# A fused cross-attention and feed-forward kernel: the last feed-forward step is done in two halves of 256 columns

## The chip, the cores and the metric

The kernel runs on one core of a Trainium2 chip. The metric is the time of one execution on the device, in microseconds (us); less is better. A core has TensorE (matrix products), VectorE, ScalarE and GpSimd (elementwise work, each with its own queue of instructions) and SyncE, which here issues all DMA transfers. In the views they are PE, DVE, ACT, POOL and SP.

## The reference

The input x has 32 sequences of 128 rows of 512 columns, and there is a context of 32 x 128 x 128. The layer computes attention and then a feed-forward block, each on a layer norm of x and each added back:

```python
def _mx_dequant(t):        # blocks of 32 along the last dimension
    max_abs = jnp.max(jnp.abs(blocks), axis=-1)
    scales = jnp.maximum(max_abs / _FP8_MAX, _EPS)
    q = (blocks / scales[..., None]).astype(jnp.float8_e4m3fn).astype(jnp.float32)
    return (q * scales[..., None]).reshape(rows, feat)

def _mx_linear(x2d, w):
    return _mx_dequant(x2d) @ _mx_dequant(w).T

gate = _mx_linear(x2d, gate_w)          # 512 -> 2048
up = _mx_linear(x2d, up_w)              # 512 -> 2048
h = jax.nn.silu(gate) * up
out = _mx_linear(h, down_w)             # 2048 -> 512

x = x + _L0_xattn_ref(_layernorm(x), ctx_512, ctx_512, q_norm_w, k_norm_w, w_out)
x = x + _L0_ffn_ref(_layernorm(x), gate_w, up_w, down_w)
```

So h is rounded, in blocks of 32 columns with one scale each, to an 8-bit float and multiplied back before the down product. The attention has 16 heads of 32 columns with 4 key and value heads, rotary embedding and a causal mask.

## The kernel before

**Tiling.** A tile is one sequence: 128 rows on the 128 partitions. The feed-forward of a tile is done in four steps of 512 of the 2048 hidden columns, so there are 32 x 4 = 128 steps (`STEPS`). An attention unit (one key and value head of a sequence) goes with each step, 16 steps ahead (`LEAD`), so in the last steps only feed-forward work is left.

**Order.** Every engine has a function `step(b, c)` that is called for each step; the step's number is b + c. `drive` writes out the first 8 steps, runs a loop for the middle, and writes out the last 32 and some more, in which what has no work left is skipped (`ffn_live(b, c)` says whether step b + c exists). The order on each engine is that of the code; the engines wait for each other by semaphores, written `ge(engine, semaphore, value)`. Each product is made of three matmuls on 16-bit parts (`three`, L644 to L648: high x high, high x low, low x high), for each of four blocks of 128 (`KT`).

**One feed-forward step**, in the order of its data, with the names and lines that the change touches:

- PE: gate product, 12 matmuls of 512 columns into the PSUM bank `bk_gate`; then up product, 12 matmuls into `bk_up` (L596 to L599).
- ACT: tanh of the gate (L725). DVE: `th` = scaled gate (L1017).
- DVE: `hh32` = up x th (L1024), largest magnitude of each block of 32 into `hmax_ps`, which lies in the first 16 columns of `bk_up` (L1026), the block scales `hm` (L1045) and their inverses `hinv` (L1047).
- POOL: `yq` = hh32 x hinv (L858). ACT: magnitude into `bk_ht` (L708). DVE: two operations that round (L997, L999). POOL: `hd` = yq x hm (L843).
- ACT: high 16-bit part of hd into `hdp` (L737). POOL: low part (L848). `hdp` holds 512 high and then 512 low columns, and there is one of it.
- SP: one transposing transfer of `hdp`, eight blocks of 128 x 128, into `hpart[step % 2]` (L494 to L500).
- PE: down product, 12 matmuls of 512 columns that add up in `bk_acc` over the four steps of a tile (L633 to L642); it stands in the code of the step two later.
- After the tile's fourth step, DVE adds the residual (L991) and SP writes the tile out (L479).

The parts from L708 on stand in the code of the next step (`ffn_live(b, c - 1)`), the down product two steps on.

```python
ge(pe, hpart_in[c % 2], turned(b, c - 2))
tile = hpart[c % 2]
for n in range(KT):
    last = three(bk_acc[:], tile[:, n, :], tile[:, KT + n, :], down_t[:, 0, KT * j + n, :],
                 down_t[:, 1, KT * j + n, :], j == 0 and n == 0, j == J - 1 and n == KT - 1)
```

Of the kernel before, what the change touches and what calls it, by code (L numbers as in the profile page):

```python
# [49 lines left out]
def bass_xattn_ffn(nc, x, ctx_in, q_norm_w, k_norm_w, w_out, gate_w, up_w, down_w,  # L50
# [23 lines left out]
    with ExitStack() as stack:  # L74
# [228 lines left out]
        hd_ready = sem("hd_ready")  # L303
        hpart_in = [sem("hpart_in0"), sem("hpart_in1")]
        hhi_ready = sem("hhi_ready")
        hlo_ready = sem("hlo_ready")
# [3 lines left out]

        block = stack.enter_context(nc.Block())


# [116 lines left out]
        def _(sp):  # L430
# [4 lines left out]
            def step(b, c):  # L435
# [57 lines left out]

                if ffn_live(b, c - 1):  # L494
                    ge(sp, hlo_ready, b + c)
                    sp.sem_inc(sp_waited, 1)
                    ge(sp, d_done, b + c - 2)
                    sp.sem_inc(sp_waited, 1)
                    sp.dma_start_transpose(hpart[(c - 1) % 2], hdp.rearrange("p w n -> p (w n)")
                                           ).then_inc(hpart_in[(c - 1) % 2], 16)  # L500
# [72 lines left out]
        def _(pe):  # L573
            def step(b, c):
# [10 lines left out]
                if ffn_live(b, c):  # L585
                    j, rows = c % J, xq[(c // 4) % 2]
                    if j == 0:
                        ge(pe, xq_in[(c // 4) % 2], dma_count(b, c))
                    cols = slice(j * 512, (j + 1) * 512)
                    ge(pe, ga_ready, b + c)  # L590
                    for k in range(KT):
                        last = three(bk_gate[:], rows[:, k, :], rows[:, KT + k, :], gate_t[:, 0, k, cols],
                                     gate_t[:, 1, k, cols], k == 0, k == KT - 1)
                    last.then_inc(g_ready, 1)
                    ge(pe, hst, 2 * b + 2 * c)
                    for k in range(KT):  # L596
                        last = three(bk_up[:], rows[:, k, :], rows[:, KT + k, :], up_t[:, 0, k, cols],
                                     up_t[:, 1, k, cols], k == 0, k == KT - 1)
                    last.then_inc(u_ready, 1)  # L599

# [92 lines left out]
        def _(act):  # L693
            def step(b, c):
# [9 lines left out]

                if ffn_live(b, c - 1):
# [27 lines left out]

                if ffn_live(b, c - 1):
# [93 lines left out]
        def _(pool):  # L828
            def step(b, c):
# [9 lines left out]

                if ffn_live(b, c - 1):  # L840
# [5 lines left out]
                if ffn_live(b, c - 1):  # L846
                    ge(pool, hhi_ready, b + c)
                    nc.gpsimd.tensor_tensor(hdp[:, 1, :], hd, hdp[:, 0, :], ALU.subtract).then_inc(hlo_ready, 1)  # L848
# [5 lines left out]

                if ffn_live(b, c):
# [95 lines left out]
        def _(v):  # L951
# [19 lines left out]
            def rest(b, c):  # L971
# [21 lines left out]

                if ffn_live(b, c - 1):
# [23 lines left out]

                if ffn_live(b, c):
                    ge(v, ga_ready, b + c + 1)  # L1020
# [20 lines left out]

                if ffn_live(b, c):
                    ge(v, hst, 2 * b + 2 * c + 1)
# [261 lines left out]
```

## Time and profile before

| | |
|---|---|
| median of three runs | 1358.58 us (1357.57 to 1358.91) |
| the profiled execution | 1357.95 us |
| its span, first to last instruction | 1356.2 us |
| its mean granted TensorE clock | 0.961 |
| TensorE busy | 1225.8 us (90%) |
| VectorE busy | 1111.4 us (82%) |
| GpSimd busy | 1038.9 us (77%) |
| ScalarE busy | 757.2 us (56%) |

The profile is of one execution; its span is 1.75 us less than its time. Busy shares add up what an engine did over the whole span. The granted clock is the share of TensorE's full 2.4 GHz that the chip let through. The timeline names each instruction with its start; in brackets stands how long its engine had been idle before it, and what ended that. The end of a matmul is modelled: two that follow each other overlap in the rows, and how fast they really follow is read from their starts.

### The profile page before, as it was taken

The page shows a single profiled execution, that of the slowest core. Times are in us where ns is not written, and L with a number is a line of the kernel's source. Part 1 is how long each engine was busy: PE and PEld are TensorE (multiplying, and loading weights), DVE is VectorE, ACT ScalarE, POOL GpSimd, SP SyncE. Part 2 cuts the span into 40 slices and gives each one's busy share as a digit, 9 for nine tenths or more (in the row PEclk, how much of TensorE's full clock was granted, in tenths as well). Part 3 has the DMA queues.
Part 4 walks back from the last instruction along what each step waited for, and adds up shares of the span by engine and source line. Part 5 has one row for each costly group of instructions (what it writes and reads, how often), then busy time and mean ns, then how long its engine had stood idle before and what let it go on. Part 6 is the DMA issues. An engine that isn't in the chain of part 4 may idle for free.

```text
span 1356.2 us, 26045 instructions
## 1 busy us (share of the span) xinstructions
PE 1225.8 (90%) x7296; PEld 602.6 (44%) x7296; DVE 1111.4 (82%) x2203; ACT 757.2 (56%) x1585; POOL 1038.9 (77%) x966
## 2 busy tenths in 40 slices
PE   0454549999999999999999999999999999999997
PEld 0233324444444444444444444444444444444442
DVE  7999778888888888888888888888888888876553
ACT  1667774565665666555555555556556556543221
POOL 3878996887888888887888888888888878765552
PEclk9975769999999999999999999999999999999998
DMA  9845744667666566655566566655666666663222
GB/s 315 308 112 131 170 94 90 122 129 139 132 134 129 128 127 128 134 128 129 130 136 129 127 124 134 129 127 129 137 133 133 130 116 133 128 127 79 62 55 55
DMA packets 467286, 177.40 MB, mean 131 GB/s; under 512 B 431904, under 2 KB 436384, under 8 KB 466208
## 3 DMA queue, kind: packets, MB, share of 16 engines
q1 hardware_dynamic: 467232, 176.77, 58.9%
q8 instruction: 23, 0.38, 0.1%
q14 instruction: 31, 0.25, 0.1%
HBM read 55.05 MB, written 16.78 MB: 53 GB/s over the span
## 4 chain that ended last, share of the span: by engine, by line
PE 67%; DVE 11%; POOL 9%; issue 7%; ACT 3%; DMA 2%; POOLq 0%; DVEq 0%; ACTq 0%; SPq 0%
PE bk_acc L646 6%; PE bk_gate L646 6%; PE bk_up L648 6%; PE bk_up L646 6%; PE bk_gate L647 6%; PE bk_up L647 6%; PE bk_gate L648 6%; PE bk_acc L648 6%; PE bk_acc L647 6%; DVE area L1138 2%; PE bk_row L646 2%; PE bk_row L647 2%; PE bk_row L648 2%; PE bk_s L618 2%; POOL area L843 2%
## 5 line engine op out<-in xcount | busy, mean ns | idle before, releaser
L708 ACT ACTIVATE bk_ht<-area 128x512 f32<-128x512 f32 x128 | 77.0, 602 | 291.6 <-POOL area L858 291.6
L848 POOL TENSOR_TENSOR area<-area 128x512 f16<-128x512 f32 x128 | 148.1, 1157 | 100.1 <-ACT area L737 100.1
L843 POOL TENSOR_TENSOR area<-area 128x512 f32<-128x512 f32 x128 | 135.6, 1059 | 110.4 <-DVE area L999 110.3
L646 PE MATMUL bk_acc<-down_t,area 128*128 128x512 f16 x512 | 195.0, 381 | 6.7 <-DMA area<-area 6.7
L646 PE MATMUL bk_gate<-gate_t,area 128*128 128x512 f16 x512 | 194.6, 380 | 1.6 <-DMA area<-area 0.9
L647 PE MATMUL bk_acc<-down_t,area 128*128 128x512 f16 x512 | 194.8, 380 | 0.0
L648 PE MATMUL bk_acc<-down_t,area 128*128 128x512 f16 x512 | 194.8, 380 | 0.0
L647 PE MATMUL bk_gate<-gate_t,area 128*128 128x512 f16 x512 | 194.6, 380 | 0.0
L648 PE MATMUL bk_gate<-gate_t,area 128*128 128x512 f16 x512 | 194.5, 380 | 0.0
L646 PE MATMUL bk_up<-up_t,area 128*128 128x512 f16 x512 | 194.0, 379 | 0.0
L647 PE MATMUL bk_up<-up_t,area 128*128 128x512 f16 x512 | 194.0, 379 | 0.0
L648 PE MATMUL bk_up<-up_t,area 128*128 128x512 f16 x512 | 194.0, 379 | 0.0
L718 ACT ACTIVATE area<-area 128x128 f32<-128x128 f32 x512 | 162.5, 388 | 30.9 <-DVE area L969 30.8
L852 POOL TENSOR_TENSOR area<-area 128x512 f16<-128x512 f32 x128 | 170.2, 1329 | 8.0 <-ACT area L731 8.0
L858 POOL TENSOR_TENSOR area<-area 128x512 f32<-128x512 f32 x128 | 142.2, 1111 | 20.8 <-DVE area L1047 20.8
L737 ACT ACTIVATE area<-area 128x512 f16<-128x512 f32 x128 | 80.6, 630 | 130.0 <-POOL area L843 127.6
L997 DVE SCALAR_TENSOR_TENSOR area<-bk_ht,area 128x512 f32<-128x512 f32 x128 | 87.7, 685 | 69.5 <-ACT bk_ht L708 69.4
L1024 DVE SCALAR_TENSOR_TENSOR area<-bk_up,area 128x512 f32<-128x512 f32 x128 | 88.5, 691 | 34.1 <-PE bk_up L648 18.5
L1017 DVE SCALAR_TENSOR_TENSOR area<-area,bk_gate 128x512 f32<-128x512 f32 x128 | 87.0, 680 | 26.0 <-ACT area L725 25.9
L725 ACT ACTIVATE area<-bk_gate,fac 128x512 f32<-128x512 f32 x128 | 85.7, 670 | 24.2 <-PE bk_gate L648 24.1
L963 DVE SCALAR_TENSOR_TENSOR area<-bk_s,fac,mask 128x512 f32<-128x512 f32 x128 | 93.6, 731 | 3.8 <-issue 3.4
L731 ACT ACTIVATE area<-area 128x512 f16<-128x512 f32 x128 | 80.2, 626 | 28.3 <-DMA area<-area 26.0
(187 smaller groups left out, 2759.1 us busy)
## 6 DMA issues: line engine op xcount, KB each, us to landing
area<-in_x_dram SPq DMA_DIRECT2D x64, 256.0 KB, 3.0
area<-area SPq DMA_TRANSPOSE x576, 3.1
x_scratch<-area SPq DMA_DIRECT2D x32, 256.0 KB, 2.2
area<-x_scratch SPq DMA_DIRECT2D x32, 256.0 KB, 3.0
out_dram<-area SPq DMA_DIRECT2D x32, 256.0 KB, 2.2
gate_t<-in_L_ffn_gate_w_dram SPq DMA_DIRECT2D x4, 1024.0 KB, 9.5
up_t<-in_L_ffn_up_w_dram SPq DMA_DIRECT2D x1, 4096.0 KB, 19.2
down_t<-in_L_ffn_down_w_dram SPq DMA_DIRECT2D x1, 4096.0 KB, 21.1
```

Of the source, the lines that this page charges most:

```text
L646: pe.matmul(dst, lhs_hi, rhs_hi, start=start, stop=False)
L647: pe.matmul(dst, lhs_hi, rhs_lo, start=False, stop=False)
L648: return pe.matmul(dst, lhs_lo, rhs_hi, start=False, stop=stop)
L718: last = nc.scalar.activation(sm[kc % 2][:, n, :], sm[kc % 2][:, n, :], ACT.Exp, bias=nmax[kc % 2][:, n:n + 1])
L843: nc.gpsimd.tensor_tensor(blocks(hd), blocks(yq[(c - 1) % 2]), spread(hm[(c - 1) % 2], NB), ALU.mult).then_inc(hd_ready, 1)
L848: nc.gpsimd.tensor_tensor(hdp[:, 1, :], hd, hdp[:, 0, :], ALU.subtract).then_inc(hlo_ready, 1)
L852: nc.gpsimd.tensor_tensor(pp[:, 1, :], sm[kc % 2].rearrange("p h t -> p (h t)"), pp[:, 0, :], ALU.subtract).then_inc(pl_ready, 1)
L858: nc.gpsimd.tensor_tensor(blocks(yq[c % 2]), blocks(hh32), spread(hinv[c % 2], NB), ALU.mult).then_inc(y_ready, 1)
L963: v.scalar_tensor_tensor(sm[kc % 2], bk_s[:].rearrange("p (h t) -> p h t", t=P), FS, mask[:].unsqueeze(1).broadcast_to([P, NR, P]), ALU.mu ...
L997: v.scalar_tensor_tensor(y, bk_ht[:], SNAP_FLOOR, y, ALU.max, ALU.add).then_inc(z_ready, 1)
L1017: v.scalar_tensor_tensor(th, th, 1.0, bk_gate[:], ALU.add, ALU.mult).then_inc(ga_ready, 1)
L1024: v.scalar_tensor_tensor(hh32, bk_up[:], H_SCALE, th, ALU.mult, ALU.mult).then_inc(h_ready, 1)
```

## The change

The step with number 127 (`final(b, c)`) is done in two halves of 256 columns, from the up product to the down product. All other steps, the gate product and the scaled gate of this one, and the residual stay.

- PE: 24 matmuls of 256 columns in place of 12 of 512; the first half into `bk_up`, the second into `bk_s`, the bank of the attention scores, which have no work left.
- DVE: the four operations up to the inverse scales are done for the first half and then for the second; the two that round likewise, on magnitudes in `bk_ht` and `bk_pt`.
- ACT and POOL: each operation once a half. Both have the two halves of an operation behind each other, and POOL has the two multiplications by `hm` ahead of the two low parts.
- `hdp` is laid out as 256 high and 256 low columns of the first half and then the same of the second, and SP issues two transposing transfers of four blocks each, with semaphores of their own (`hpart_last` is new).
- PE takes the blocks of the down product in the new layout (0 with 2, 1 with 3, then 4 with 6, 5 with 7) and waits for the second transfer ahead of its third block.

```diff
+        HALF = 256
+        last_up = (bk_up, bk_s)
+        last_abs = (bk_ht, bk_pt)
+        def final(b, c):
+            return isinstance(b, int) and b + c == STEPS - 1
+        def side(half):
+            return slice(half * HALF, (half + 1) * HALF)
+        def side_parts(half):
+            return hdp.rearrange("p w n -> p (w n)")[:, half * C:(half + 1) * C]
...
@@ SyncE
-                if ffn_live(b, c - 1):
+                if final(b, c - 1):
+                    for half in range(2):
+                        ge(sp, hlo_ready, STEPS + half)
+                        sp.sem_inc(sp_waited, 1)
+                        if half == 0:
+                            ge(sp, d_done, b + c - 2)
+                            sp.sem_inc(sp_waited, 1)
+                        sp.dma_start_transpose(hpart[(c - 1) % 2][:, half * KT:(half + 1) * KT, :], side_parts(half)
+                                               ).then_inc((hpart_in[(c - 1) % 2], hpart_last)[half], 16)
+
+                elif ffn_live(b, c - 1):
...
@@ TensorE
+                    if final(b, c):
+                        for half in range(2):
+                            cols = slice(j * 512 + half * HALF, j * 512 + (half + 1) * HALF)
+                            for k in range(KT):
+                                last = three(last_up[half][:, 0:HALF], rows[:, k, :], rows[:, KT + k, :],
+                                             up_t[:, 0, k, cols], up_t[:, 1, k, cols], k == 0, k == KT - 1)
+                            last.then_inc(u_ready, 1)
...
-                        last = three(bk_acc[:], tile[:, n, :], tile[:, KT + n, :], down_t[:, 0, KT * j + n, :],
+                        hi, lo = n, KT + n
+                        if final(b, c - 2):
+                            hi, lo = n + n // 2 * 2, n + n // 2 * 2 + 2
+                            if n == 2:
+                                ge(pe, hpart_last, 16)
+                        last = three(bk_acc[:], tile[:, hi, :], tile[:, lo, :], down_t[:, 0, KT * j + n, :],
...
@@ ScalarE
+                if final(b, c - 1):
+                    ge(act, q_ready, b + c - 1)
+                    for half in range(2):
+                        ge(act, y_ready, STEPS + half)
+                        nc.scalar.activation(last_abs[half][:, 0:HALF], yq[(c - 1) % 2][:, side(half)], ACT.Abs,
+                                             scale=SNAP).then_inc(a_ready, 1)
...
+                if final(b, c - 1):
+                    ge(act, hpart_in[c % 2], turned(b, c - 2))
+                    for half in range(2):
+                        ge(act, hd_ready, STEPS + half)
+                        nc.scalar.activation(side_parts(half)[:, 0:HALF], hd[:, side(half)], ACT.Copy
+                                             ).then_inc(hhi_ready, 1)
...
@@ GpSimd
+                if final(b, c - 1):
+                    ge(pool, hlo_ready, b + c - 1)
+                    for half in range(2):
+                        ge(pool, q_ready, STEPS + half)
+                        nc.gpsimd.tensor_tensor(blocks(hd[:, side(half)]), blocks(yq[(c - 1) % 2][:, side(half)]),
+                                                spread(hm[(c - 1) % 2][:, side_blocks(half)], NB // 2), ALU.mult
+                                                ).then_inc(hd_ready, 1)
+                    for half in range(2):
+                        ge(pool, hhi_ready, STEPS + half)
+                        nc.gpsimd.tensor_tensor(side_parts(half)[:, HALF:2 * HALF], hd[:, side(half)],
+                                                side_parts(half)[:, 0:HALF], ALU.subtract).then_inc(hlo_ready, 1)
...
+                if final(b, c):
+                    ge(pool, hd_ready, b + c - 1)
+                    for half in range(2):
+                        ge(pool, hinv_ready, STEPS + half)
+                        nc.gpsimd.tensor_tensor(blocks(yq[c % 2][:, side(half)]), blocks(hh32[:, side(half)]),
+                                                spread(hinv[c % 2][:, side_blocks(half)], NB // 2), ALU.mult
+                                                ).then_inc(y_ready, 1)
...
@@ VectorE
+                if final(b, c - 1):
+                    for half in range(2):
+                        y, a = yq[(c - 1) % 2][:, side(half)], last_abs[half][:, 0:HALF]
+                        ge(v, a_ready, STEPS + half)
+                        v.scalar_tensor_tensor(y, a, SNAP_FLOOR, y, ALU.max, ALU.add).then_inc(z_ready, 1)
+                        ge(v, z_ready, STEPS + half)
+                        v.scalar_tensor_tensor(y, a, SNAP_FLOOR, y, ALU.max, ALU.subtract).then_inc(q_ready, 1)
...
+                if final(b, c):
+                    ge(v, ga_ready, STEPS)
+                    ge(v, y_ready, b + c)
+                    ge(v, hst, 2 * b + 2 * c)
+                    ge(v, hd_ready, b + c - 1)
+                    for half in range(2):
+                        peaks = hmax_ps[:, side_blocks(half)]
+                        low, inv = hm[c % 2][:, side_blocks(half)], hinv[c % 2][:, side_blocks(half)]
+                        ge(v, u_ready, STEPS + half)
+                        v.scalar_tensor_tensor(hh32[:, side(half)], last_up[half][:, 0:HALF], H_SCALE,
+                                               th[:, side(half)], ALU.mult, ALU.mult).then_inc(h_ready, 1)
+                        ge(v, h_ready, STEPS + half)
+                        v.tensor_reduce(peaks, blocks(hh32[:, side(half)]), AX, ALU.max, apply_absolute_value=True
+                                        ).then_inc(hst, 1)
+                        ge(v, hst, 2 * b + 2 * c + 2 * half + 1)
+                        v.tensor_scalar(low, peaks, 1.0 / FP8_MAX, FFL, ALU.mult, ALU.max).then_inc(hst, 1)
+                        ge(v, hst, 2 * b + 2 * c + 2 * half + 2)
+                        v.reciprocal(inv, low).then_inc(hinv_ready, 1)
```

VectorE's queue from the scaled gate of step 127 to the end of the program, before:

```order
L1017 SCALAR_TENSOR_TENSOR area<-area,bk_gate 128x512 [waits th_ready]
L1024 SCALAR_TENSOR_TENSOR area<-bk_up,area 128x512 [waits y_ready,hst,u_ready,ga_ready]
L1026 TENSOR_REDUCE bk_up<-area 128x16 [waits h_ready]
L1045 TENSOR_SCALAR area<-bk_up,fac 128x16 [waits hd_ready,hst]
L1047 RECIPROCAL area<-area 128x16 [waits hst]
L997 SCALAR_TENSOR_TENSOR area<-bk_ht,area 128x512 [waits a_ready]
L999 SCALAR_TENSOR_TENSOR area<-bk_ht,area 128x512 [waits z_ready]
```

and the same queue now, behind the same scaled gate:

```order
L1112 SCALAR_TENSOR_TENSOR area<-bk_up,area 128x256 [waits hd_ready,hst,u_ready,y_ready,ga_ready]
L1115 TENSOR_REDUCE bk_up<-area 128x8 [waits h_ready]
L1118 TENSOR_SCALAR area<-bk_up,fac 128x8 [waits hst]
L1120 RECIPROCAL area<-area 128x8 [waits hst]
L1112 SCALAR_TENSOR_TENSOR area<-bk_s,area 128x256 [waits u_ready]
L1115 TENSOR_REDUCE bk_up<-area 128x8 [waits h_ready]
L1118 TENSOR_SCALAR area<-bk_up,fac 128x8 [waits hst]
L1120 RECIPROCAL area<-area 128x8 [waits hst]
L1074 SCALAR_TENSOR_TENSOR area<-bk_ht,area 128x256 [waits a_ready]
L1076 SCALAR_TENSOR_TENSOR area<-bk_ht,area 128x256 [waits z_ready]
L1074 SCALAR_TENSOR_TENSOR area<-bk_pt,area 128x256 [waits a_ready]
L1076 SCALAR_TENSOR_TENSOR area<-bk_pt,area 128x256 [waits z_ready]
```

Six operations have become twelve of half the width, and the first half's scaling is complete before the second half's begins.

GpSimd's queue at its end, before; the first two rows are the back-multiplication and the low part of step 126, the last three belong to step 127:

```order
L843 TENSOR_TENSOR area<-area 128x512 [waits hlo_ready,q_ready]
L848 TENSOR_TENSOR area<-area 128x512 [waits hhi_ready]
L858 TENSOR_TENSOR area<-area 128x512 [waits hd_ready,hinv_ready]
L843 TENSOR_TENSOR area<-area 128x512 [waits hlo_ready,q_ready]
L848 TENSOR_TENSOR area<-area 128x512 [waits hhi_ready]
```

and now:

```order
L911 TENSOR_TENSOR area<-area 128x512 [waits hlo_ready,q_ready]
L916 TENSOR_TENSOR area<-area 128x512 [waits hhi_ready]
L927 TENSOR_TENSOR area<-area 128x256 [waits hinv_ready,hd_ready]
L927 TENSOR_TENSOR area<-area 128x256 [waits hinv_ready]
L900 TENSOR_TENSOR area<-area 128x256 [waits q_ready,hlo_ready]
L900 TENSOR_TENSOR area<-area 128x256 [waits q_ready]
L905 TENSOR_TENSOR area<-area 128x256 [waits hhi_ready] x2
```

The low part of the first half stands behind the back-multiplication of the second.

## Rows read from the trace of the kernel before

**Rows 1.** The page's first part: busy us, share of the span, instructions.

```profile
PE 1225.8 (90%) x7296; PEld 602.6 (44%) x7296; DVE 1111.4 (82%) x2203; ACT 757.2 (56%) x1585; POOL 1038.9 (77%) x966
```

**Rows 2.** Timeline: start, us, engine, instruction, [idle before, releaser]; last step, other engines.

```profile
1334.44 0.69 DVE L1017 SCALAR_TENSOR_TENSOR area<-area,bk_gate 128x512 f32<-128x512 f32 x1 [0.65 <-ACT area L725]
...
1335.65 1.16 POOL L848 TENSOR_TENSOR area<-area 128x512 f16<-128x512 f32 x1 [0.74 <-ACT area L737]
...
1336.36 0.69 DVE L1024 SCALAR_TENSOR_TENSOR area<-bk_up,area 128x512 f32<-128x512 f32 x1 [1.24 <-PE bk_up L648]
...
1338.09 0.25 DVE L1047 RECIPROCAL area<-area 128x16 f32<-128x16 f32 x1
...
1338.42 1.05 POOL L858 TENSOR_TENSOR area<-area 128x512 f32<-128x512 f32 x1 [1.62 <-DVE area L1047]
...
1339.50 0.60 ACT L708 ACTIVATE bk_ht<-area 128x512 f32<-128x512 f32 x1 [3.93 <-POOL area L858]
...
1340.86 0.69 DVE L999 SCALAR_TENSOR_TENSOR area<-bk_ht,area 128x512 f32<-128x512 f32 x1
...
1341.63 1.05 POOL L843 TENSOR_TENSOR area<-area 128x512 f32<-128x512 f32 x1 [2.16 <-DVE area L999]
...
1342.71 0.63 ACT L737 ACTIVATE area<-area 128x512 f16<-128x512 f32 x1 [2.61 <-POOL area L843]
1343.42 1.15 POOL L848 TENSOR_TENSOR area<-area 128x512 f16<-128x512 f32 x1 [0.74 <-ACT area L737]
```

**Rows 3.** The chain that ended last, in order of time: start us, us, what.

```profile
1344.72 3.02 DMA area<-area
```

**Rows 4.** Timeline of TensorE's last products and the residual behind them.

```profile
1335.89 0.38 PE L648 MATMUL bk_up<-up_t,area 128*128 128x512 f16 x1
...
1340.06 0.39 PE L646 MATMUL bk_acc<-down_t,area 128*128 128x512 f16 x1 [1.20 <-DMA area<-area]
...
1342.44 0.38 PE L648 MATMUL bk_acc<-down_t,area 128*128 128x512 f16 x1
...
1347.79 0.61 PE L646 MATMUL bk_acc<-down_t,area 128*128 128x512 f16 x1 [4.97 <-DMA area<-area]
...
1352.21 0.38 PE L648 MATMUL bk_acc<-down_t,area 128*128 128x512 f16 x1
1352.81 0.75 DVE L991 SCALAR_TENSOR_TENSOR area<-bk_acc,fac,area 128x512 f32<-128x512 f32 x1 [11.26 <-PE bk_acc L648]
```

**Rows 5.** Windows: stretch, length, busy us of PE, PEld, DVE, ACT, POOL, granted clock, DMA.

```profile
1338.40:1340.20 1.80, 0.60 (x4) 0.11 (x2) 0.07 (x1) 0.60 (x1) 1.05 (x1) 1.00 0.64 121
...
1342.80:1344.30 1.50, 0.02 (x1) 0.00 (x0) 0.00 (x0) 0.54 (x1) 0.88 (x1) 1.00 0.00 0
1344.30:1345.80 1.50, 0.00 (x0) 0.00 (x0) 0.00 (x0) 0.00 (x0) 0.27 (x1) 0.77 0.00 0
...
1347.80:1351.20 3.40, 3.40 (x9) 1.20 (x10) 0.00 (x0) 0.00 (x0) 0.00 (x0) 0.50 0.00 0
```

**Rows 6.** Groups by line and shape: busy us, mean ns; DVE, then ACT, then POOL.

```profile
L1038 DVE TENSOR_TENSOR area<-bk_qo,area 128x128 f32<-128x128 f32 x128 | 37.3, 292 | 5.4
...
L1150 DVE TENSOR_REDUCE peak<-area 128x1 f32<-128x256 f32 x2 | 0.8, 406 | 0.0
...
L790 ACT ACTIVATE area<-area 128x256 f16<-128x256 f32 x32 | 12.8, 400 | 0.0
...
L879 POOL TENSOR_TENSOR area<-area 128x512 f16<-128x512 f32 x32 | 37.0, 1155 | 0.1
...
L882 POOL TENSOR_TENSOR area<-area 128x128 f16<-128x128 f32 x32 | 13.6, 425 | 0.0
```

**Rows 7.** Line L450 alone, all its four-block transposes: from issue to landing.

```profile
DMA to landing us min/median/max: 2.4/2.4/6.8
```

**Rows 8.** Timeline of SyncE's queue in the loop: two transposes issued behind each other.

```profile
1004.97 1.19 SPq L450 DMA_TRANSPOSE area<-area  x1
1006.21 1.23 SPq L452 DMA_TRANSPOSE area<-area  x1
```

More of the change, by code:

```diff
@@ L304, in bass_xattn_ffn @@
         hpart_in = [sem("hpart_in0"), sem("hpart_in1")]
+        hpart_last = sem("hpart_last")
         hhi_ready = sem("hhi_ready")
@@ L311, in bass_xattn_ffn, with side_blocks @@
         block = stack.enter_context(nc.Block())
+        HALF = 256
[5 more added lines that the diff above has]
+            return slice(half * HALF, (half + 1) * HALF)
+        def side_blocks(half):
+            return slice(half * NB // 2, (half + 1) * NB // 2)
+        def side_parts(half):
+            return hdp.rearrange("p w n -> p (w n)")[:, half * C:(half + 1) * C]
         def ge(eng, s, value):
@@ L595, in step @@
                     ge(pe, hst, 2 * b + 2 * c)
[L596 to L599, printed above, removed]
+                    if final(b, c):
[5 more added lines that the diff above has]
+                            last.then_inc(u_ready, 1)
+                    else:
+                        for k in range(KT):
+                            last = three(bk_up[:], rows[:, k, :], rows[:, KT + k, :], up_t[:, 0, k, cols],
+                                         up_t[:, 1, k, cols], k == 0, k == KT - 1)
+                        last.then_inc(u_ready, 1)
                 if unit(4):
@@ L702, in tile_live @@
                     return (kc - p) % 4 == 0 and (live or 0 <= b + kc - p < STEPS)
-                if ffn_live(b, c - 1):
+                if final(b, c - 1):
[4 more added lines that the diff above has]
+                                             scale=SNAP).then_inc(a_ready, 1)
+                elif ffn_live(b, c - 1):
                     ge(act, y_ready, b + c)
@@ L732, in step @@
                                          ).then_inc(ph_ready, 1)
-                if ffn_live(b, c - 1):
+                if final(b, c - 1):
[4 more added lines that the diff above has]
+                                             ).then_inc(hhi_ready, 1)
+                elif ffn_live(b, c - 1):
                     ge(act, hd_ready, b + c)
@@ L837, in tile_live @@
                     return (kc - p) % 4 == 0 and (live or 0 <= b + kc - p < STEPS)
-                if ffn_live(b, c - 1):
+                if final(b, c - 1):
[9 more added lines that the diff above has]
+                                                side_parts(half)[:, 0:HALF], ALU.subtract).then_inc(hlo_ready, 1)
+                elif ffn_live(b, c - 1):
                     ge(pool, q_ready, b + c)
@@ L844, in step @@
                                             ).then_inc(hd_ready, 1)
-                if ffn_live(b, c - 1):
+                if ffn_live(b, c - 1) and not final(b, c - 1):
                     ge(pool, hhi_ready, b + c)
@@ L853, in step @@
                                             ALU.subtract).then_inc(pl_ready, 1)
-                if ffn_live(b, c):
+                if final(b, c):
[5 more added lines that the diff above has]
+                                                ).then_inc(y_ready, 1)
+                elif ffn_live(b, c):
                     ge(pool, hinv_ready, b + c + 1)
@@ L992, in rest @@
                                            ).then_inc(yout_ready, 4)
-                if ffn_live(b, c - 1):
+                if final(b, c - 1):
[5 more added lines that the diff above has]
+                        v.scalar_tensor_tensor(y, a, SNAP_FLOOR, y, ALU.max, ALU.subtract).then_inc(q_ready, 1)
+                elif ffn_live(b, c - 1):
                     y = yq[(c - 1) % 2]
@@ L1017, in rest @@
                     v.scalar_tensor_tensor(th, th, 1.0, bk_gate[:], ALU.add, ALU.mult).then_inc(ga_ready, 1)
-                if ffn_live(b, c):
+                if final(b, c):
[16 more added lines that the diff above has]
+                        v.reciprocal(inv, low).then_inc(hinv_ready, 1)
+                elif ffn_live(b, c):
                     ge(v, ga_ready, b + c + 1)
@@ L1040, in rest @@
                                     ).then_inc(ao_ready, 1)
-                if ffn_live(b, c):
+                if ffn_live(b, c) and not final(b, c):
                     ge(v, hst, 2 * b + 2 * c + 1)
```

## The prediction

> **What bounds the kernel now.** First the busy shares: TensorE is busy in 90% of the span [rows 1]. In the body of the kernel it is fed without a break, so time can be won there only by taking matmuls away. The change touches only the last of the 128 feed-forward steps, so I read the timeline from 1334 us to the end. What the reader is to see there is that the last step is a serial relay. TensorE starts the last matmul of its last up product at 1335.89 [rows 4]. From then on one engine works and the others wait: VectorE until 1338.34, GpSimd 1338.42, ScalarE 1339.50, VectorE in two operations until 1340.86 + 0.69, GpSimd 1341.63, ScalarE 1342.71, GpSimd 1343.42 to 1344.57 [rows 2]. Then the transposing transfer is under way for 3.02 us [rows 3], and at 1347.79 TensorE starts the last twelve matmuls, after 4.97 us without work [rows 4]. The last of them starts at 1352.21, VectorE adds the residual at 1352.81, and the output leaves behind it. Before this relay the down product of step 126 runs from 1340.06 with its last matmul starting at 1342.44 [rows 4]; it depends on a transfer that the change leaves alone.
>
> The second thing is the clock. The granted clock is 1.00 (2.4 GHz) through the 1.20 us pause before 1340.06 and the burst behind it. In the 4.97 us pause it is 0.77 on the mean of 1344.30 to 1345.80, and it is 0.50 (1.2 GHz) while nine of the twelve last matmuls run [rows 5]. The twelve start within 4.42 us (1352.21 - 1347.79), where the twelve before them start within 2.38 us (1342.44 - 1340.06) [rows 4]: 0.216 us each at the upper level.
>
> **Up product.** Twelve matmuls of 512 columns become 24 of 256. At the upper level I take 0.108 us each, half of 0.216, so the 24 end when the twelve did. The last one of before started at 1335.89 [rows 4], so the product began at 1333.52 and its first half is done at 1334.8. An extra of 0.02 us on each of the 24 would make 0.5 us; for the down products it would lie in the 1.20 us pause before 1340.06, and 0.3 us of it would reach the second half's chain. The first half can be read at about 1335.06 (the full product was read at 1336.36, 0.25 us behind its end at 1336.11), but the scaled gate is finished only at 1334.44 + 0.69 = 1335.13 [rows 2]. So the first half starts at 1335.17, 1.2 us ahead of before.
>
> **Prices of a half.** VectorE: 0.69 us at 512 columns [rows 2], 0.292 at 128 and 0.406 for a reduction of 256 [rows 6]. The line through the first two gives 0.42 at 256, and I take that for the four operations on 256 columns of each half. The two on 8 columns I put at 0.22 and 0.20, a little under the 0.25 us of the reciprocal on 16 columns [rows 2]; at whole prices the end is about 0.1 us later. GpSimd: the subtraction takes 1.155 at 512 and 0.425 at 128 [rows 6], so 1.90 ns per column and 0.18 fixed, which makes 0.67 at 256; the multiplication (1.05 at 512 [rows 2]) with the same fixed part makes 0.62. Its bounds are 0.53 (exactly half) and 0.67. ScalarE: 0.40, a row of 256 columns [rows 6].
>
> **Transfers.** Each half is a transpose of four blocks. The trace has such ones, the query transposes: they land 2.4 us after issue, in the best and the median case, against 3.02 for eight blocks [rows 3, 7]. The queue takes 1.19 us to issue one, and the next goes out 1.24 us behind it (1004.97, 1006.21) [rows 8]. So the second half's transfer starts at least 1.25 us after the first.
>
> **The relay in halves**, with the hand-over gaps seen in [rows 2] (0.035 us within VectorE, 0.03 or 0.08 between engines):
> VectorE scales the first half until 1336.54 and the second until 1337.94. GpSimd is busy with step 126 until 1335.65 + 1.16 = 1336.81 [rows 2], then divides the first half until 1337.46 and the second, which it must wait for, until 1338.63. ScalarE: 1337.89 and 1339.07. VectorE rounds, two operations a half, until 1338.85 and 1339.97. GpSimd multiplies back until 1339.55 and 1340.67. ScalarE makes the high parts by 1340.43 (it waits for the landing of step 126's transfer, at about 1340.0, which before was long past) and 1341.10. GpSimd has both multiplications ahead of the subtractions in its queue, so the first low part is done only at 1341.37, the second at 1342.07. SyncE issues the first transfer at 1341.52 (0.15 us behind, as at 1344.57 to 1344.72), landing 1343.92; the second at 1342.77, held by the first one's issue and not by its data, landing 1345.17. TensorE is free of step 126 at 1342.65, starts six matmuls at 1343.97, and is through with them at 1345.26, just behind the second landing; the other six start at once, the last of all at 1346.34 and not 1352.21.
>
> **The sum.** The first down matmul starts 3.82 us earlier (1347.79 to 1343.97). The twelve start within 2.38 us and not 4.42, because the pause ahead is 1.15 us by the view's count instead of 4.97: 2.05 us. The second half's transfer costs nothing, covered by the first six matmuls with 0.04 us to spare. Together 5.9 us. What follows the last matmul (the residual, the output transfer) is as before. Added waits: TensorE's wait for the second half stands in the middle of the last product, with nothing but its own six matmuls behind it. SyncE's second wait has only the output behind it. Twelve more matmuls, six more VectorE operations, two more on ScalarE and three on GpSimd are in the sum above. Everything ahead of the last up product is instruction for instruction as before, so I put it at nothing. The profiled execution of before took 1357.95 us for a span of 1356.2, so it would be 1352.1; the median of the three runs is 0.63 us above it, which makes 1352.7.
>
> A rule to weigh: the GPSIMD Engine Reference of the Trainium skill (section 3.1) gives 4497 ns for an elementwise addition of 2048 fp32 columns. Joined to the trace's 1.05 us at 512 this leaves no fixed part at all, an estimate of 0.48 us for a half and an end 0.3 us earlier; the trace's own pair at 128 and 512 columns shows a fixed 0.18 us [rows 6], and the sum goes by that.
>
> **Rivals.**
> 1. *The clock falls all the same.* TensorE works in short pieces at the end: 2.6 us, a pause, 1.3 us, perhaps a pause, 1.3 us. If the clock went down in the pause before 1343.97, twelve starts at the lower level would lie about 0.427 us apart and the end be 2.5 us later: gain 3.3, 1355.2 us. For it: the clock did go down at the end of before. Against it: it stayed at 1.00 through a pause as long as the new one, and until after 1344.30, 1.5 us into a pause [rows 5]. The Trainium skill's page TensorE: Matmul & The Clock Gate (HAM oscillation) says that bursts shorter than the DMA wait beside them lose the clock every time; by that rule this rival would win.
> 2. *The transfers do not overlap.* If the second transpose moved only when the first had landed, it would land at 1346.4 and the last six matmuls start 1.2 us later: gain 4.7, 1353.9. Against it, two transposes are issued 1.24 us apart where the first lands only after 2.4 [rows 7, 8].
> 3. *Halves as dear as wholes.* This one ends on the other side. It is one mechanism: an operation's price does not fall with its width. With VectorE at 0.69, GpSimd at 1.05 and 1.16, ScalarE at 0.62 and the transfer at 3.02 in each half, the first transfer goes out at 1344.82, later than the whole one of before (1344.72); TensorE starts at 1347.87 with a fallen clock, and the end is 0.1 to 0.6 us later: up to 1359.2. It decides from a half at about 0.94 of the whole. Against it are all of [rows 6]. For GpSimd alone at whole price the gain is still 4.5 us.
> 4. *The change does nothing*, since something else ends last. The timeline has nothing but this relay after 1342.9, and TensorE's 4.97 us are put down to the relay's transfer [rows 4]; I give it next to nothing.
>
> **How the numbers follow.** Forecast 0.68, rival 1 0.14, rival 2 0.10, rival 3 or a half dearer than 0.9 of a whole 0.06, anything slower still 0.02. The forecast's own ends: GpSimd at half price (-0.3), transfers landing at 3.0 each (+0.6), VectorE at 0.50 (+0.5), and the spread of the median, 1357.57 to 1358.91, so 0.7 either way; from 1351.7 to 1353.9. The range runs from 1351.5 to 1355.3, so as to take in rivals 1 and 2. About 0.2%, 2.7 us, can be told from no change. The forecast and rival 2 are beyond it, rival 1 with 3.3 us mostly. Faster 0.89, within 0.2% 0.09, slower 0.02.
>
> **What would show it.** In the changed kernel's timeline: the first operation on 256 columns starts within 0.1 us of the scaled gate's end; GpSimd's subtractions follow each other with no idle time; the two four-block transfers are issued about 1.25 us apart; TensorE's pause before the last product reads about 1.2 us, none or little stands before its seventh matmul, and all twelve lie 0.216 us apart at a granted clock of 1.00; the span is near 1350.3. It would be wrong if the clock column shows 0.50 after 1343, if the four-block transfers land after 3 us or more, or if anything moved before 1333.5.

## The result and the profile after

The changed kernel took 1350.16 us in the median of six runs (1349.06 to 1352.22), beside 1358.07 for before (six runs, 1354.14 to 1358.91). The ratio is 0.9949 with a 95% interval of 0.9936 to 0.9961: 5.3 to 8.7 us faster. Two later comparisons gave 0.9954 (0.9943 to 0.9966) and 0.9947 (0.9934 to 0.9961). Over all comparisons of this study before ran 54 times, with a median of 1357.1 us (1353.9 to 1359.1), and the changed kernel 17 times, with 1351.2 (1348.8 to 1353.0). That is 5.9 us apart. Of the 54, 16 come from a series in which the changed kernel did not run; without them before has a median of 1357.5, 6.4 us apart. The three comparisons by themselves have 7.9, 5.8 and 6.6 us between their medians, so the gain is known to a microsecond and not to a tenth. The profiled execution of the changed kernel was its slowest of the first six: 1352.22 us for a span of 1350.4.

The timeline of the last step in the changed kernel, without TensorE; the columns are those of [rows 2]:

```profile
1334.64 0.69 DVE L1101 SCALAR_TENSOR_TENSOR area<-area,bk_gate 128x512 f32<-128x512 f32 x1 [0.65 <-ACT area L774]
...
1335.36 0.42 DVE L1112 SCALAR_TENSOR_TENSOR area<-bk_up,area 128x256 f32<-128x256 f32 x1
...
1337.79 0.20 DVE L1120 RECIPROCAL area<-area 128x8 f32<-128x8 f32 x1
...
1338.08 0.62 POOL L927 TENSOR_TENSOR area<-area 128x256 f32<-128x256 f32 x1 [0.49 <-DVE area L1120]
...
1338.72 0.39 ACT L751 ACTIVATE bk_pt<-area 128x256 f32<-128x256 f32 x1 [0.66 <-POOL area L927]
...
1340.24 0.94 ACT L787 ACTIVATE area<-area 128x256 f16<-128x256 f32 x2 [1.13 <-DMA area<-area]
...
1340.73 1.30 POOL L905 TENSOR_TENSOR area<-area 128x256 f16<-128x256 f32 x2
...
1341.56 2.50 SPq L520 DMA_TRANSPOSE area<-area  x2
```

Against [rows 2], the whole relay of halves fits where before had its first two thirds. The first half starts 0.03 us behind the scaled gate's end, and the two low parts are through in one stretch of 1.30 us. The last products, to be set beside [rows 4]:

```profile
1342.65 0.38 PE L690 MATMUL bk_acc<-down_t,area 128*128 128x512 f16 x1
1344.00 0.39 PE L688 MATMUL bk_acc<-down_t,area 128*128 128x512 f16 x1 [0.98 <-DMA area<-area]
...
1345.09 0.38 PE L690 MATMUL bk_acc<-down_t,area 128*128 128x512 f16 x1
1345.39 0.39 PE L688 MATMUL bk_acc<-down_t,area 128*128 128x512 f16 x1
...
1346.48 0.38 PE L690 MATMUL bk_acc<-down_t,area 128*128 128x512 f16 x1
1347.07 0.75 DVE L1067 SCALAR_TENSOR_TENSOR area<-bk_acc,fac,area 128x512 f32<-128x512 f32 x1 [7.04 <-PE bk_acc L690]
```

The pause of 4.97 us is now 0.98, and the twelve matmuls start within 2.48 us instead of 4.42. Between the sixth and the seventh lie 0.30 us and not 0.216: the second transfer is waited for by 0.08 us. The clock, in the windows of [rows 5]:

```profile
1342.80:1344.30 1.50, 0.52 (x4) 0.18 (x3) 0.00 (x0) 0.00 (x0) 0.00 (x0) 1.00 0.56 112
1344.30:1345.80 1.50, 1.50 (x8) 0.53 (x7) 0.00 (x0) 0.00 (x0) 0.00 (x0) 1.00 0.30 59
```

It is 1.00 where before had 0.77 and then 0.50. Measured from the start of the last scaled gate, the span of before ends 21.76 us later (1356.2 - 1334.44), that of the changed kernel 15.76 us later (1350.4 - 1334.64): 6.00 us less.

### The profile page after: what moved, and what is told of

Read it like the earlier page. It is cut to its first block, busy times and chain, and to the rows that moved or that the text cites. A ratio compares the mean times of both kernels' runs of the same rounds, so it can differ in the third digit from the quotient of the medians.

```text
span 1350.4 us, 26081 instructions
## 1 busy us (share of the span) xinstructions
PE 1226.0 (91%) x7308; PEld 603.9 (45%) x7308; DVE 1110.1 (82%) x2209; ACT 757.6 (56%) x1587; POOL 1040.0 (77%) x969
## 4 chain that ended last, share of the span: by engine, by line
PE 72%; DVE 10%; POOL 7%; issue 5%; ACT 3%; DMA 2%; DVEq 0%; POOLq 0%; ACTq 0%; SPq 0%
PE bk_acc L688 7%; PE bk_gate L688 7%; PE bk_gate L690 7%; PE bk_acc L690 7%; PE bk_acc L689 7%; PE bk_gate L689 7%; PE bk_up L688 7%; PE bk_up L689 7%; PE bk_up L690 7%; DVE area L1241 2%; DMA area<-area 2%; PE bk_row L688 2%; PE bk_row L689 2%; PE bk_row L690 2%; PE bk_s L655 2%
```

## The experiments

"From the last gate" below is the time from the start of the last scaled gate to the end of the span. It leaves out what differs ahead of the last step.

**The changed kernel again.** 

> The changed kernel once more, timed in five rounds, to settle the size of the gain and where executions of one kernel differ. Theory: the last step saves 5.9 us in every execution, and what the executions differ by (1349.1 to 1352.2 us in the six of the changed kernel, 1354.1 to 1358.9 in the six of before) lies ahead of it. Then the stretch from the start of the last scaled gate to the end of the span is 15.8 us again (21.8 before), within 0.1, whatever the span is, and the ratio comes near 0.9957. Rival: the last step itself saves more in most executions than in the profiled one (7 us or more); then that stretch is shorter by 1 us or more in an execution near 1350, and the ratio is again near 0.995.

Ratio 0.9954 (0.9943 to 0.9966), median 1351.21. From the last gate 15.79 us (1351.2 - 1335.41). For the last step the theory holds, and a last step that saves 7 us in most executions, the rival, is out by this trace and this ratio. No execution below 1351 us was traced in this kernel.

**Clock alone.** The kernel before with this behind the down product of step 126:

```diff
+                    if not live and b + c - 2 == STEPS - 2:
+                        for n in range(20):
+                            pe.matmul(bk_s[:], tile[:, 0, :], down_t[:, 0, n % 16, :], start=True, stop=True)
```

> The kernel before, with 20 matmuls of 512 columns whose result nobody reads, issued behind the down product of step 126, so that TensorE works while the last transfer is under way. Nothing else is changed. It takes the clock term by itself. Theory: the last twelve matmuls start at the same 1347.8 us, now 0.216 us apart at a granted clock of 1.00, so the end is 2.05 us earlier: span 1354.2 where before had 1356.2, ratio 0.9985. Rival: the twelve slow matmuls are slow for another reason (their operands just landed): no gain.

Ratio 0.9985 (0.9976 to 0.9995). Its timeline and a window of its last product:

```profile
1346.34 0.39 PE L649 MATMUL bk_acc<-down_t,area 128*128 128x512 f16 x1 [0.70 <-DMA area<-area]
...
1348.72 0.38 PE L651 MATMUL bk_acc<-down_t,area 128*128 128x512 f16 x1
```

```profile
1346.30:1349.00 2.70, 2.66 (x12) 1.09 (x12) 0.00 (x0) 0.00 (x0) 0.00 (x0) 1.00 0.00 0
```

The twelve start within 2.38 us at a clock of 1.00. From the last gate 19.76 us, 2.00 less than before. The clock term of the sum is shown by itself, against the first trace of before; a second trace of before, further on, makes it 2.5.

**Transfers alone.** The last step at whole width, `hdp` written in the new layout, two transfers. The cut shown is SyncE's, against the kernel before:

```diff
-                    ge(sp, hlo_ready, b + c)
+                    for half in range(2):
+                        ge(sp, hlo_ready, STEPS)
...
+                        sp.dma_start_transpose(hpart[(c - 1) % 2][:, half * KT:(half + 1) * KT, :], side_parts(half)
+                                               ).then_inc((hpart_in[(c - 1) % 2], hpart_last)[half], 16)
```

> The last step at its whole width of 512 columns on all engines; only the transfer goes as two of four blocks, in the new layout. Theory: the first transfer is issued at 1344.7 as before, lands after 2.4 and not 3.0 us, and TensorE starts 0.6 us earlier with the clock at its lower level, as before; gain 0.6 us. Rival, if the transfers were what the change gains by: 3 us or more.

```profile
1347.92 0.61 PE L690 MATMUL bk_acc<-down_t,area 128*128 128x512 f16 x1 [4.41 <-DMA area<-area]
...
1351.78 0.38 PE L692 MATMUL bk_acc<-down_t,area 128*128 128x512 f16 x1
```

The pause is 4.41 us and not 4.97: the expected 0.6. Here the clock came back within the burst two to three matmuls sooner than in before's profile, which gives another 0.6 us: 20.58 us from the last gate. The ratio of 0.9998 (0.9989 to 1.0008) cannot tell 0.6 us from nothing, but excludes 3.

**Halves, one transfer.** The loop over two transfers is replaced by one of eight blocks behind the second half, and the wait in the middle of the product is gone.

> All engines in halves as in the changed kernel, but one transfer of eight blocks behind the second half. Theory: it is issued 0.7 us later than the first of two (1342.2), lands after 3.0, and TensorE starts at about 1345.3 after a pause of 2.4 us by the view. The granted clock of before fell between 1345.0 and 1345.5 in its pause. If it holds here, the end is 4.6 us earlier than before, 1.3 later than in the changed kernel; if it falls, 2.5 to 3 us earlier than before.

```profile
1342.29 1.23 SPq L518 DMA_TRANSPOSE area<-area  x1
1345.38 0.39 PE L684 MATMUL bk_acc<-down_t,area 128*128 128x512 f16 x1 [2.25 <-DMA area<-area]
```

Ratio 0.9961 (0.9946 to 0.9976), 16.93 us from the last gate: 1.17 more than the changed kernel, 4.8 less than before. The clock held through a pause of 2.25 us. So the second transfer is worth 1.2 us when the clock holds, and the halves of the engines with the clock that they save are worth the rest.

**Up product whole.** Besides this, VectorE takes both halves from `bk_up` once the whole product is there, and keeps the block maxima in `bk_s`:

```diff
-                    if final(b, c):
+                    if False:
                         for half in range(2):
                             cols = slice(j * 512 + half * HALF, j * 512 + (half + 1) * HALF)
```

> The changed kernel with the up product done whole (12 matmuls of 512 columns), everything behind it in halves. It takes away the early start of VectorE alone. Theory: the first half starts 1.2 us later, when the whole up product is done, and the relay behind it keeps its length, so the end is 1.2 us later than in the changed kernel: 17.0 us from the last scaled gate to the end of the span, against 15.8 and the 21.8 of before; the clock stays at 1.00 through a pause of 2.1 us. Ratio 0.9966. Rival: the early start is lost further on in any case, where VectorE and GpSimd are still busy with step 126, and this version is within 0.4 us of the changed kernel.

Its profiled execution ended 18.58 us from the last gate, not 17.0:

```profile
1343.73 2.50 SPq L520 DMA_TRANSPOSE area<-area  x2
1346.20 0.39 PE L688 MATMUL bk_acc<-down_t,area 128*128 128x512 f16 x1 [2.19 <-DMA area<-area]
...
1350.86 0.75 DVE L1067 SCALAR_TENSOR_TENSOR area<-bk_acc,fac,area 128x512 f32<-128x512 f32 x1 [8.61 <-PE bk_acc L690]
```

```profile
1343.00:1346.00 3.00, 1.00 (x5) 0.27 (x3) 0.00 (x0) 0.40 (x1) 1.20 (x2) 1.00 0.22 44
1346.00:1346.50 0.50, 0.30 (x2) 0.19 (x3) 0.00 (x0) 0.00 (x0) 0.00 (x0) 1.00 0.47 96
1346.50:1350.00 3.50, 3.50 (x10) 1.24 (x9) 0.00 (x0) 0.00 (x0) 0.00 (x0) 0.51 0.12 24
```

The product starts 10.58 us from the last gate (9.36 in the changed kernel), so the 1.2 us are as expected. But here the clock fell, and it did so after TensorE had resumed. The residual starts 4.66 us after the product (3.07 in the changed kernel): the other 1.6 us. Of its ten runs eight took 1349.9 to 1352.6 us and two 1355.5 and 1356.0, the profiled one among these; that the clock fell in only these two is likely from the times but not seen. Nothing tells why it fell here and held through the longer pause of the version with one transfer. Ratio 0.9965 (0.9955 to 0.9975).

**VectorE helps.** The cuts show the other buffer and VectorE's two added operations; GpSimd does only the first half of each, and ScalarE and SyncE wait for the new semaphores:

```diff
-            return hdp.rearrange("p w n -> p (w n)")[:, half * C:(half + 1) * C]
+            return aop.rearrange("p w n -> p (w n)")[:, half * C:(half + 1) * C]
...
+                    v.tensor_tensor(blocks(hd[:, side(1)]), blocks(yq[(c - 1) % 2][:, side(1)]),
+                                    spread(hm[(c - 1) % 2][:, side_blocks(1)], NB // 2), ALU.mult
+                                    ).then_inc(hd_last, 1)
+                    ge(v, hhi_ready, STEPS + 1)
+                    v.tensor_tensor(side_parts(1)[:, HALF:2 * HALF], hd[:, side(1)], side_parts(1)[:, 0:HALF],
+                                    ALU.subtract).then_inc(hlo_last, 1)
```

> The changed kernel, in whose last step the high and low parts go into the idle buffer of the attention output, so that ScalarE need not wait for the transfer of step 126, and VectorE does the back-multiplication and the low part of the second half, so that GpSimd can do the low part of the first half at once. Theory: the first transfer is issued 0.7 us earlier, and the second, 1.25 us behind it, is no later than that allows; the last product starts 0.65 us earlier and the stretch from the last scaled gate to the end is 15.1 us where the changed kernel has 15.8. Ratio 0.9952. Rival: VectorE's own two operations are later than GpSimd's were, so the second transfer is the one waited for, and the gain is below 0.3 us.

```profile
1341.58 0.69 POOL L907 TENSOR_TENSOR area<-area 128x256 f16<-128x256 f32 x1 [0.58 <-ACT area L789]
...
1342.42 2.51 SPq L522 DMA_TRANSPOSE area<-area  x2
```

From the last gate 15.41 us, 0.36 less than the changed kernel; the first transfer is out 6.53 us from the last gate and not 6.92. It is neither case: the second transfer is not what holds it, but the first part's own chain (GpSimd, ScalarE, GpSimd, each with its hand-over) is 0.3 us longer than I had priced it (ScalarE's high part took 0.42 us, GpSimd's low part 0.69). Ratio 0.9958 (0.9944 to 0.9972), by time the same as the changed kernel.

**Before, a second trace.** 

> The kernel before once more, for a second trace of it. Theory: from the last scaled gate to the end of the span 21.8 us again, and what its time differs by from the first trace's lies ahead of the first scaled gate. Rival: the last step differs by 0.5 us or more between executions, for instance because the clock comes back at another of the last matmuls.

```profile
1347.79 0.61 PE L646 MATMUL bk_acc<-down_t,area 128*128 128x512 f16 x1 [4.98 <-DMA area<-area]
...
1352.46 0.63 PE L648 MATMUL bk_acc<-down_t,area 128*128 128x512 f16 x1
```

22.28 us from the last gate, so the rival has it: the last product started 13.37 us from the last gate (13.35 in the first trace), but the clock stayed at 0.50 to its end, where in the first trace it came back for the last three matmuls. The saving of the last step is 6.0 or 6.5 us by this alone. The clock also fell at another moment of the same pause, which begins at about 1342.8 in both. The windows in which it fell, first in the first trace and then in this one:

```profile
1345.00:1345.50 0.50, 0.00 (x0) 0.00 (x0) 0.00 (x0) 0.00 (x0) 0.00 (x0) 0.62 0.00 0
```

```profile
1346.50:1347.00 0.50, 0.00 (x0) 0.00 (x0) 0.00 (x0) 0.00 (x0) 0.00 (x0) 0.72 1.12 206
```

**TensorE kept busier in all of the preparation.**

```diff
                     if 3 <= t < SLOTS - 1:
                         wait_lo(pe, t - 3)
+                        for n in range(6):
+                            pe.matmul(t_bank(t)[:, 0:256], ident16[:],
+                                      minus16[:].unsqueeze(1).broadcast_to([P, 2, P]), start=True, stop=True)
```

> The changed kernel, with six matmuls of 256 columns whose result nobody reads ahead of each transposed weight tile in the preparation (the stretch up to about 215 us, where the granted clock changes between its levels and is 0.64 to 0.67 on the mean of 80 to 225 us). In the six traces so far the first scaled gate starts at 210.2 to 212.3 us, earliest where that mean is highest, and the time from there to the last scaled gate differs by 0.6 us only. Theory: the executions differ because the clock falls and rises at other moments of the preparation; with TensorE kept busier the clock stays higher, the first scaled gate starts at 210 us or earlier, and the times of the rounds lie closer together (within 2 us, where the changed kernel has 3 and before has 5). Rival: the spread comes from elsewhere (transfers); then the first scaled gate is not earlier, or later by the added matmuls, and the spread stays.

The clock rose to 0.81 on the mean of 80 to 225 us, but the first scaled gate came later (213.3 us), and the ratio is 0.9967 (0.9955 to 0.9979). The runs spread over 2.2 us (3.2, 2.9 and 2.7 in the three series of the changed kernel). In this form the theory fell: 0.65 or 0.67 on that mean does not order the executions, and 288 added matmuls cost more than the clock gives.

Comparing the traces operation by operation then showed one place. In nine of the ten traces whose preparation is unchanged, VectorE's operations agree within 0.15 us up to 147.4 us, and differ by 1.6 us at 155 to 157. Between lies one burst of twelve matmuls. The tenth, of the version with the whole up product, is another case: it is 0.9 us late from 12.5 us on and 1.5 us late from 64 us on, while the granted clock is 1.00, and its burst begins at 146.5. In the second trace of the changed kernel, its instructions by line (duration in ns, minimum/median/maximum, first and last start in us):

```profile
L688 PE MATMUL bk_row<-wo_t,area x4: 604/634/634, 145.1 to 148.9; 128*128 128x512 f16 x4
L689 PE MATMUL bk_row<-wo_t,area x4: 393/634/634, 145.5 to 149.3; 128*128 128x512 f16 x4
L690 PE MATMUL bk_row<-wo_t,area x4: 379/634/634, 145.9 to 149.6; 128*128 128x512 f16 x4
```

and in the first trace of before:

```profile
L646 PE MATMUL bk_row<-wo_t,area x4: 379/506/634, 145.0 to 148.0; 128*128 128x512 f16 x4
L647 PE MATMUL bk_row<-wo_t,area x4: 379/454/634, 145.5 to 148.2; 128*128 128x512 f16 x4
L648 PE MATMUL bk_row<-wo_t,area x4: 379/380/634, 145.9 to 148.4; 128*128 128x512 f16 x4
```

| trace | last of the twelve starts | first scaled gate | last scaled gate | from the last gate |
|---|---|---|---|---|
| clock alone | 148.0 | 210.2 | 1332.94 | 19.76 |
| before | 148.4 | 211.1 | 1334.44 | 21.76 |
| changed, third | 148.4 | 211.1 | 1333.71 | 15.79 |
| changed, first | 149.2 | 211.9 | 1334.64 | 15.76 |
| before, second | 149.2 | 212.4 | 1334.42 | 22.28 |
| halves, one transfer | 149.3 | 212.0 | 1334.77 | 16.93 |
| VectorE helps | 149.4 | 212.6 | 1335.89 | 15.41 |
| changed, second | 149.6 | 212.2 | 1335.41 | 15.79 |
| transfers alone | 149.6 | 212.3 | 1335.12 | 20.58 |
| up product whole | 149.9 | 212.2 | 1335.62 | 18.58 |

A late burst goes with late gates, but not exactly. From the first scaled gate to the last it takes 1122.0 to 1123.5 us, and the two traces of before, 1.3 us apart at the first gate, are 0.02 us apart at the last. The burst is one source of the differences, not the only one.

**Busy ahead of that burst.**

```diff
                 early_steps(i, step)
+                for n in range({34: 10, 35: 3}.get(i, 0)):
+                    pe.matmul(bk_row[:], ident16[:], gate_t[:, 0, n % 4, 0:512], start=True, stop=True)
```

> The changed kernel, with thirteen matmuls of 512 columns whose result nobody reads, placed in the pauses of TensorE between 135 and 142 us of the preparation. The traces of unchanged preparations agree to 0.1 us up to 145 us. There a burst of twelve matmuls of 512 columns (the first output projection) starts at 145.1 at the lower clock, and the clock rises within it at another matmul in each: the last of the twelve starts at 148.0 to 149.6 us, and the first scaled gate, 210.2 to 212.6 us, follows it. Theory: with the clock up before the burst, all twelve start within 2.4 us (last at 147.5), the first scaled gate is at 210 us or earlier, and the median of the rounds is 1.5 us below the changed kernel's 1350.2 to 1351.2. Rival: another burst further on (190 to 200 us) makes up for it, or the added matmuls themselves hold the preparation up; then the first scaled gate stays at 211 to 212 and the time with it.

> The kernel with VectorE helping in the last step and the idle buffer for the parts, together with the thirteen matmuls ahead of the burst in the preparation. Theory: the two add up, 0.4 us at the end (15.4 us from the last scaled gate on) and 1.5 us in the preparation: ratio to before near 0.994. Rival: only the end is left, ratio near 0.9955.

The two came out differently, and that is telling. With VectorE helping too, the clock was up when the burst began:

```profile
L690 PE MATMUL bk_row<-wo_t,area x4: 379/379/379, 144.3 to 146.3; 128*128 128x512 f16 x4
L691 PE MATMUL bk_row<-wo_t,area x4: 379/379/379, 144.6 to 146.5; 128*128 128x512 f16 x4
L692 PE MATMUL bk_row<-wo_t,area x4: 379/379/379, 144.8 to 146.7; 128*128 128x512 f16 x4
```

Its first scaled gate was at 210.0 us, earlier than in any other trace, its span 1347.9, and its median 1349.69 (ratio 0.9938, 0.9925 to 0.9952), the fastest version of this study. In the trace of the other the added matmuls raised the clock to 0.84 on the mean of 135 to 145 us, but it had fallen again when the burst began at 144.7:

```profile
L690 PE MATMUL bk_row<-wo_t,area x4: 379/478/634, 145.6 to 148.3; 128*128 128x512 f16 x4
```

The last of the twelve started at 148.3, the first gate at 211.6, median 1350.63 (ratio 0.9945, 0.9931 to 0.9959). The preparation is the same in both, so thirteen matmuls don't settle the level of the burst, and two traces can't say whether they make the upper one likelier. In the one trace with the whole burst at the upper level everything behind starts earlier: the last gate is at 1332.46 us, 0.5 to 3.4 us before those of the table. That the median gains 1.5 us by it is not shown: this version also has the 0.4 us from the last step, and the intervals overlap. The added matmuls alone are 0.6 us below the changed kernel in the same series, where 1.5 were expected.

**The changed kernel, third time.** 

> The changed kernel for a third time, on the same chip as the two before, for the size of the gain and its spread. Theory: a gain of 6.0 us (0.9956), with 15.8 us from the last scaled gate to the end; the first scaled gate between 210 and 213 us as the burst at 145 us has it. Rival: a gain of 7 us or more in the median, as the first comparison had it.

Median 1351.25, ratio 0.9947 (0.9934 to 0.9961), 15.79 us from the last gate, first scaled gate at 211.1. On the same chip the version with both changes was 1.6 us faster in the median, with ratios whose intervals overlap.

## Why the prediction missed

The time is 1.3 us below the range, whose lower end was 1351.5. By its own steps:

- **Up product and first half.** Right: 24 matmuls 0.109 us apart, the first half started 0.03 us behind the scaled gate, and counted from the gate VectorE had scaled the first half at the expected 2.10 us and the second at 3.35, 0.15 earlier than expected. The whole-product run lost the 1.2 us named for it.
- **Prices of a half.** VectorE 0.42 and 0.43 (0.42 taken), the small ones 0.23 and 0.20, GpSimd 0.62 and 0.67 (0.62 and 0.67), ScalarE 0.39 and 0.42 (0.40). Right to 0.02 us.
- **Transfers.** Issued 1.31 us apart (1.25 taken), landing after 2.4 and 2.5 us (2.4 taken). So the second was 0.08 us late for the seventh matmul, where 0.04 us to spare was forecast.
- **The start of the last product**: 3.99 us earlier, counted from the gate (13.35 to 9.36); 3.82 forecast. The difference is the second half's early scaling. **The clock**: 1.94 us (4.42 to 2.48); 2.05 forecast. The clock alone gave 2.00.
- **The sum** of 5.9 us: 6.00 between the first two profiles, 6.5 against the second trace of before, 5.9 between the medians of all runs. Rivals 1 to 4 are out in the three traces of this kernel; rival 1 is real next to it, in the version with the whole up product. The rule from the Trainium skill (TensorE: Matmul & The Clock Gate, HAM oscillation) named with rival 1 was read wrongly: it is about bursts shorter than the wait beside them, and here the bursts, 2.6 and 2.5 us, are longer than the pause of 0.98 us.
- **From the sum to the time.** This step failed, as the prediction put it: "the median of the three runs is 0.63 us above it, which makes 1352.7", with "the spread of the median, 1357.57 to 1358.91, so 0.7 either way". The profile came out as forecast: a span of 1350.4 us for 1350.3, a profiled execution of 1352.22 us for 1352.1. But the median of the six lay 2.06 us below the profiled execution and not 0.63 above it. Three runs had been taken for the kernel's spread. Of the 54 runs of before the median is 1357.1, 1.5 us below that of the three and 0.9 below its profiled execution, and they span 5.2 us. Measured from 1357.1 the same sum gives 1351.2, below the range too, and 17 runs of the changed kernel give just that; the 1350.16 of the first six is 1 us lower, inside the 4.2 us over which its runs lie. The range's term for the spread, 0.7 us either way, came from the same three runs. A profiled execution is not the middle of its series either: in nine of the eleven series here that have one, it was slower than the median of the others, by 1.5 us in the middle one. It also stands first in each series, and which of the two does it is open. What makes the executions differ is shown in part only: the clock row of the page stands between the two levels from the third to the sixth slice of the span (0.76, 0.55, 0.70 and 0.60 on the means), and one burst in it moves what follows by up to 1.6 us.

## What to carry to other kernels

At the end of a kernel, where one engine after the other works on the last tile, halves pay twice: the relay overlaps with itself, and TensorE's pause becomes short enough that the last product runs at the upper clock. Price it by lines through operations of two widths in the same trace; against the trace it was read from, that was good to 0.2 us in 6. Before such a small gain is turned into a time, take more than three runs, and don't take the profiled one for their middle. Look for bursts of matmuls that begin at the lower clock on the critical path: the one looked at here started its last matmul anywhere within 1.6 us.

## What was not expected of the hardware

- The clock fell 0.3 to 0.5 us after TensorE had resumed from a pause of 2.19 us, and then cost eight matmuls; in another kernel it held through a pause of 2.25 us. A pause that ends is not yet a clock that is kept. The Trainium skill, TensorE: Matmul & The Clock Gate (HAM oscillation), has a kernel whose clock falls at every wait behind a burst shorter than the wait. The traces here agree in all but one case: behind bursts of about 2.6 us it fell in the pauses of 4.97, 4.98 and 4.41 us and held through those of 0.98 to 1.20 and 2.25, but it fell just after the one of 2.19, shorter than its burst.
- The same burst of twelve matmuls, starting at 145.0 to 145.1 us in nine traces that agree within 0.15 us until then, got its clock back after two to ten of them, and the last product of before after nine or not at all.
